# A decoder layer with attention, retention and experts: the factor gate over row sum sent through DRAM as rows, not turned by TensorE

## The chip, the cores and the metric

One core of a Trainium2 chip. The metric is the device time of one execution in microseconds (us). The kernel before takes 481.53 us, the median of three runs (481.04 to 483.76).

## The reference

The input x holds 8 batches of 256 tokens of width 128, in f32; ctx has the same shape. Three parts are computed, each added to x:

```
x = x + attention(layernorm(x))      # 16 heads of 64, causal; each head's result times sigmoid(x @ Wg), then @ Wout
x = x + retention(layernorm(x), ctx) # 16 heads of 8, decayed causal products of ctx with itself
x = x + experts(layernorm(x))        # top 3 of 12 experts per token, 128 -> 512 -> 128, gelu
```

The change is about one factor in the attention. With P the unnormalized exponentials of a head, sum(P) their sum over a row and g the sigmoid gate of that token and head, the head's result is (P @ V) * g / sum(P). There is one such factor g / sum(P) for each token and head.

## The kernel before, in words

Everything runs in f32 on one core. The attention goes through the 8 batches (b) one after the other, and within a batch through 8 pairs of heads (s = 0 to 7). For each engine the order of its instructions is written out by hand, and semaphores join the engines; an engine that waits holds up all that stands behind the wait in its own order.

The work is a pipeline of steps, one step for each pair. In step s of batch cur:

- PE (TensorE) makes the scores of pair s (`scores`, L905), the queries and keys of pair s+1 (`qk_of`, L885), turns the exponentials of pair s-1 (`turn`, L928) and multiplies the turned exponentials of pair s-2 with V (`weigh`, L945).
- DVE (VectorE) works out the factor of pair s-1 (`ratio`, L1296), the row maxima of pair s (`maxima`, L1286) and scales the result of pair s-2 (`scale_out`, L1306).
- ACT (ScalarE) copies queries and keys out, takes the exponentials of pair s with their row sums (`probs`, L710), and copies the turned exponentials of pair s-1 out of PSUM (`pT_out`, L720).

Pair 1 is an exception: its `ratio` stands at the end of step 1. Between these lie the pieces of the other layers, for the batch before (prev) and the one before that (older): output projection, retention, norms, routing to the experts. POOL (GpSimd) makes the retention's products (`kv`, L535), rotates queries and keys (L497 to L502), and sends each token of a finished batch to its experts' rows in DRAM by indirect DMA (`send`, L569).

The factor before the change: `rr` is the reciprocal of the row sums, 128 x 4 (L1302). L1303 multiplies it with the gate and spreads it to `rg`, 128 x 256, tokens on the partitions. But P @ V comes out of PE with tokens along the free axis (`ob`), so the factor has to be turned: L942 turns `rg` by two 128 x 128 transposes into the last 128 columns of the two PSUM banks `tb`, whose other 384 columns hold the turned exponentials. `pT_out` copies all 512 columns of each bank, and `scale_out` (L1308) multiplies `ob` with those columns of `pT`.

SP (SyncE) is used for DMA alone. Its order before: all inputs and weights at the start (L365 to L378, the experts' weights among them: `wup_all` in one DMA of 3 MB, `wdn_all` in 12 of 256 KB), then one load of `ctx_b` per batch (L383), then in the last batch the padding of the experts' rows (L408 to L410, a loop of 12 DMAs of 390 KB, each with its address read from `pad_row`), then the loads of the experts' tiles (`load`, L386).

The experts work on 35 tiles of gathered token rows, with buffers for 6. Tiles 0 to 6 are planned and loaded in the last attention batch, tiles 7 to 9 after it, and tile 10 (the constant NEXT) is the first that needs the final counts of the last batch. `turn_tokens` (L1117) is PE's first work on a tile and waits for its load. In PE's order the turn of tile 0 stands inside the last `turn` of the attention (L939), and that of tile n+1 ahead of the up projection of tile n (L1200). Rows that no token fills must hold padding before a tile with such rows is loaded; before, `begin` on POOL (L576) waits for the padding.

Of the kernel before, what the change touches and what calls it, by code (L numbers as in the profile page):

```python
# [10 lines left out]
I32 = mybir.dt.int32  # L11
# [28 lines left out]
CAP = N + SLOTS  # L40
PAD = 2 * S + SLOTS
ROWS = E * CAP + SLOTS
# [12 lines left out]
MAX8 = 8  # L55
LGW = E + MAX8


# [27 lines left out]
def decoder(nc, x, ctx, norm_w, wq, wkv, wout, wg, f_wg, f_wup, f_bup, f_wdown, f_bdown, tables, out):  # L86
    with ExitStack() as stack:
# [52 lines left out]
        rr = sb("rr", [P, T, 2])  # L140
        rg = sb("rg", [P, 2, T, P])
        oT = sb("oT", [P, PAIRS, T, P])
# [43 lines left out]
        packed = sb("packed", [P, T, TOPK, ROW])  # L186
        padding = sb("padding", [P, PAD // P, ROW])
        count = sb("count", [P, E])
# [98 lines left out]

        LAST_CHAIN = 3

        def score_bank(w, h):  # L290
# [3 lines left out]
        def score_place(w, h):  # L294
# [68 lines left out]
        def _(sp):  # L363
# [9 lines left out]
            sp.dma_start(bup_rows[:, :], f_bup.rearrange("e (c p) -> (e c) p", p=P)).then_inc(ld_wo, 16)  # L373
            sp.dma_start(bdn_sb[:, :, :], f_bdown.rearrange("(a e) d -> a e d", a=1).broadcast_to([P, E, D])).then_inc(ld_bd, 16)

            sp.dma_start(wup_all[:, :, :], f_wup.rearrange("e d n -> d e n")).then_inc(ld_up, 16)
            for e in range(E):
                sp.dma_start(wdn_all[:, e, :, :], f_wdown[e].rearrange("(c p) d -> p c d", p=P)).then_inc(ld_dn, 16)  # L378

            ctx_v = ctx.rearrange("b (t p) d -> b p t d", p=P)  # L380
            with sp.Fori(0, B - 1) as i:
                sp.wait_ge(p_kv, at((i, 1), T, 0))
                sp.dma_start(ctx_b[:, :, :], ctx_v[bass.ds(i + 1, 1)].rearrange("a p t d -> p (a t) d")).then_inc(ld_ctx, 16)  # L383
# [23 lines left out]
            sp.wait_ge(v_pad, 1)  # L407
            with sp.Fori(0, E) as i:  # L408
                r = sp.value_load(pad_row[0:1, bass.ds(i, 1)], min_val=0, max_val=E * CAP - PAD)
                sp.dma_start(xs[bass.ds(r, PAD), :].rearrange("(a p) w -> p a w", p=P), padding[:, :, :]).then_inc(padded, 16)  # L410
            sp.wait_ge(v_first, 1)
# [32 lines left out]
        def _(pool):  # L444
# [32 lines left out]
            pool.memset(padding[:, :, D + 1:ROW], 0.0).then_inc(tables_ready, 1)  # L477
            pool.iota(padding[:, :, D:D + 1].bitcast(I32), [[0, PAD // P], [0, 1]], base=SKIP, channel_multiplier=0).then_inc(tables_ready, 1)

# [3 lines left out]
            pool.wait_ge(tables_ready, 7)  # L483
            pool.dma_start(xs[E * CAP:ROWS, :].rearrange("(a p) w -> p a w", p=P), padding[:, 0:SLOTS // P, :]).then_inc(dispatched, 16)
            pool.memset(spare_p[:, :], 0.0)
# [89 lines left out]
            def begin(b):  # L575
                if b == B - 2:  # L576
                    pool.wait_ge(padded, E * 16)
# [88 lines left out]
        def _(act):  # L666
# [152 lines left out]
            def up_high(n):  # L819
                table, k = place_of(n)  # L820
                if n == BIG:
                    act.wait_ge(v_plan, 2)
                if n == 0:
                    act.wait_ge(v_first, 1)
                    act.wait_ge(ld_up, 16)
# [43 lines left out]
        def _(pe):  # L869
# [58 lines left out]
            def turn(b, s):  # L928
                pe.wait_ge(a_P, at(b, PAIRS, s + 1))

                wait(pe, a_PT, at(b, PAIRS, s))
                if s == 1:
                    pe.wait_ge(v_V, at(b, 2, 2))
                    pe.wait_ge(a_V, at(b, 2, 2))
                for h in range(2):
                    for k in range(BLOCKS):
                        pe.transpose(tb[h][:, k * P:(k + 1) * P], p_sb[:, s % 2, h, k * P:(k + 1) * P], ident[:, :])  # L937
# [270 lines left out]
        def _(dve):  # L1208
            for k, shift in enumerate((INPUT_SHIFT, RESIDUAL_SHIFT)):
                dve.memset(unshift[:, k:k + 1], -0.5 * shift * float(np.log(2.0)))  # L1210
            dve.memset(ones[:, :], 1.0).then_inc(consts_v, 1)
            dve.memset(base[:, E:E + 1], float(E * CAP))
            dve.memset(lg[:, :, E:LGW], NEG).then_inc(consts_v, 1)
# [46 lines left out]

            CHAIN = 32
            sent = [0]
# [33 lines left out]
            def ratio(b, s, link):  # L1296
                if s == 0:
                    dve.wait_ge(a_ge, at(b, 1, 1))
                    link(dve.tensor_scalar(gate1[:, :, :], gexp[:, :, :], 1.0, None, ALU.add))
                    link(dve.reciprocal(gate[:, :, :], gate1[:, :, :]))  # L1300
                dve.wait_ge(a_P, at(b, PAIRS, s + 1))
                link(dve.reciprocal(rr[:, :, :], total[:, s % 2, :, :]))  # L1302
                dve.tensor_tensor(rg[:, s % 2, :, :].rearrange("p t (h d) -> p t h d", h=2), bc(rr[:, :, :], 3, DH),  # L1303
                                  bc(gate[:, :, 2 * s:2 * s + 2], 3, DH), ALU.mult).then_inc(v_rg, 1)

            def scale_out(b, s):  # L1306
                dve.wait_ge(pe_PV, at(b, PAIRS, s + 1))
# [379 lines left out]
            for s in range(2, PAIRS):  # L1687
                if s == 2:
                    dve.wait_ge(v_filled, B - 1)
                    dve.tensor_copy(pad_row[:, :], filled[:, :]).then_inc(v_pad, 1)  # L1690
                step(b, b - 1, None, None, s, link)
# [82 lines left out]
```

## Time and profile before

| | |
|---|---|
| median of 3 runs | 481.53 us (481.04 to 483.76) |
| profiled execution: its own time | 485.56 us |
| profiled execution: span from first to last instruction | 483.7 us |
| PE busy | 446.8 us, 92% |
| DVE busy | 365.7 us, 76% |
| ACT busy | 335.8 us, 69% |
| POOL busy | 247.9 us, 51% |
| mean granted TensorE clock | 0.968 |

The attention fills the time to about 350 us, eight batches with some 40 us each in the middle; the experts' tiles fill the rest. A clock of 1.00 is the full 2.4 GHz, 0.5 is 1.2 GHz. PE's loads of weights (PEld) lie beside its products, and a busy PE is not a PE at its peak. Idle time of an engine is put down to the instruction that released it.

### The profile page before, as it was taken

What the parts mean: (1) busy time and instruction counts of PE and PEld (TensorE: products, weight loads), DVE (VectorE), ACT (ScalarE), POOL (GpSimd) and SP (SyncE); (2) the same over time, 40 slices, a digit from 0 to 9 for tenths busy, and PEclk for the clock granted to TensorE, in tenths of its full rate; (3) what the DMA queues carried; (4) which work ended last, traced back from release to release, by engine and by line L of the source; (5) the groups of instructions that cost most, each with busy time, mean ns of one, the idle gap of its engine ahead of it and who ended that gap; (6) DMA issues with size and microseconds to landing.
All of it is one profiled execution on the core that took longest, in us unless ns stands there. A gap on an engine that the chain in (4) does not pass through costs nothing.

```text
span 483.7 us, 12430 instructions
## 1 busy us (share of the span) xinstructions
PE 446.8 (92%) x3664; PEld 375.8 (78%) x3664; DVE 365.7 (76%) x1225; ACT 335.8 (69%) x1041; POOL 247.9 (51%) x368
## 2 busy tenths in 40 slices
PE   6899999999999999999999999795987999999970
PEld 5677877887887887788788788563756999999970
DVE  3776678897897898889789789969477757765656
ACT  3899867876868877787686887554255767676650
POOL 5230043558268276555825827664383656676650
PEclk9999999999999999999999999978798999999995
DMA  8990000000000000000000000993001133222157
GB/s 264 369 284 15 0 3 1 0 27 14 2 16 22 6 16 17 11 0 27 17 0 22 17 6 20 213 191 88 23 23 44 48 104 89 75 75 63 56 149 205
DMA packets 43877, 31.68 MB, mean 66 GB/s; under 512 B 3795, under 2 KB 40071, under 8 KB 43840
## 3 DMA queue, kind: packets, MB, share of 16 engines
q1 hardware_dynamic: 39936, 24.22, 20.0%
q0 software_dynamic: 3472, 6.49, 4.2%
q10 hardware_dynamic: 432, 0.53, 0.4%
q8 instruction: 17, 0.28, 0.2%
q14 instruction: 20, 0.16, 0.1%
HBM read 18.91 MB, written 13.04 MB: 66 GB/s over the span
## 4 chain that ended last, share of the span: by engine, by line
PE 58%; POOL 12%; DVE 10%; issue 9%; ACT 5%; DMA 2%; SPq 2%; POOLq 0%; ACTq 0%; DVEq 0%
PE zb L882 7%; PE ob L953 6%; PE zb L1171 5%; PE sc L924 5%; PE ob L1171 5%; PE xb L1027 4%; PE xb L1002 3%; POOL tokens_by_expert L571 3%; POOL kv L535 3%; PE tb_a L937 3%; PE tb_b L937 2%; PE sc L882 2%; PE sc L1141 2%; SPq L432 2%; PE tb_a L882 2%
## 5 line engine op out<-in xcount | busy, mean ns | idle before, releaser
L638 POOL DMA_INDIRECT results_by_token<-y_sb,row_i x59 | 58.7, 995 | 35.2 <-DVE y_sb L1682 14.8
L708 ACT ACTIVATE qk<-zb 128x512 f32<-128x512 f32 x64 | 38.1, 595 | 50.2 <-PE zb L882 49.5
L715 ACT ACTIVATE p_sb<-sc,nmx 128x128 f32<-128x128 f32 x128 | 47.6, 372 | 20.7 <-DVE nmx L1290 20.2
L717 ACT ACTIVATE p_sb<-sc,nmx 128x256 f32<-128x256 f32 x128 | 61.7, 482 | 0.0
L558 POOL TENSOR_TENSOR spare_p<-tri 128x1 f32<-128x1 f32 x36 | 7.3, 201 | 105.5 <-DVE xn L1374 68.5
L953 PE MATMUL ob<-pT,v_sb 128*64 128x256 f32 (+1 forms) x512 | 58.4, 351 | 0.4 <-DVE oT L1308 0.4
L924 PE MATMUL sc<-qk 64*128 64x256 f32 (+1 forms) x512 | 57.9, 344 | 0.5 <-ACT qk L708 0.5
L571 POOL DMA_INDIRECT tokens_by_expert<-packed,slot_i x48 | 47.7, 993 | 8.9 <-issue 7.9
L924 PEld LDWEIGHTS sc<-qk 64*128 64x128 f32 x512 | 45.4, 191 | 3.7 <-ACT qk L708 0.6
L953 PEld LDWEIGHTS ob<-pT,v_sb 128*64 128x64 f32 x512 | 32.2, 141 | 20.2 <-issue 10.5
L1308 DVE TENSOR_TENSOR oT<-ob,pT 128x256 f32<-128x256 f32 x64 | 27.0, 422 | 25.7 <-PE ob L953 25.0
L1290 DVE TENSOR_REDUCE nmx<-sc 128x2 f32<-128x512 f32 x64 | 43.4, 679 | 0.0
L724 ACT ACTIVATE pT<-tb_a 128x512 f32<-128x512 f32 x64 | 39.4, 616 | 2.7 <-PE tb_b L942 2.7
L724 ACT ACTIVATE pT<-tb_b 128x512 f32<-128x512 f32 x64 | 39.9, 623 | 0.0
L1303 DVE TENSOR_TENSOR rg<-rr,gate 128x256 f32<-128x256 f32 x64 | 35.5, 554 | 2.2
L882 PE MATMUL zb<-xT_hi,wqk_hi 128*128 128x256 f32 x112 | 35.8, 320 | 0.0
L937 PE MATMUL tb_a<-ident,p_sb 128*128 128x128 f32 x192 | 31.9, 275 | 2.3 <-ACT pT L724 2.2
L815 ACT ACTIVATE hT<-sc,bup_sb 128x256 f32<-128x256 f32 (+1 forms) x72 | 26.0, 439 | 8.8 <-PE sc L1141 5.8
L1171 PE MATMUL zb<-wdn_all,hT 128*128 x248 | 30.7, 275 | 1.5 <-ACT hT L815 1.5
L882 PE MATMUL zb<-xT_hi,wqk_lo 128*128 128x256 f32 x112 | 31.5, 281 | 0.0
L937 PE MATMUL tb_b<-ident,p_sb 128*128 128x128 f32 x192 | 31.4, 273 | 0.0
L882 PE MATMUL zb<-xT_lo,wqk_hi 128*128 128x256 f32 x112 | 31.3, 279 | 0.0
(310 smaller groups left out, 1307.1 us busy)
## 6 DMA issues: line engine op xcount, KB each, us to landing
tokens_by_expert<-padding SPq DMA_DIRECT2D x12, 390.0 KB
xg<-tokens_by_expert SPq DMA_DIRECT2D x24, 130.0 KB, 2.2
wup_all<-in_L_ffn_Wup SPq DMA_DIRECT2D x1, 3072.0 KB, 15.6
wdn_all<-in_L_ffn_Wdown SPq DMA_DIRECT2D x12, 256.0 KB, 4.9
wkv_sb<-in_L_attn_Wkv SPq DMA_DIRECT2D x2, 512.0 KB, 6.4
ctx_b<-in_ctx SPq DMA_DIRECT2D x8, 128.0 KB, 2.0
out<-x_all SPq DMA_DIRECT2D x4, 256.0 KB, 3.4
results_by_token<-y_sb,row_i POOLq DMA_INDIRECT x59
```

Source lines behind the costliest of these rows:

```text
L571: pool.indirect_dma_start(out=xs, out_offset=bass.IndirectOffsetOnAxis(ap=slot_i[:, t, k:k + 1], axis=0), in_=packed[:, t, k, :], in_offse ...
L638: pool.indirect_dma_start(out=ys, out_offset=bass.IndirectOffsetOnAxis(ap=row_i[:, u, a:a + 1], axis=0), in_=y_sb[:, u, a, :], in_offset=None,
L708: act.activation(qk[:, :, :].rearrange("p h j -> p (h j)"), zb[:, :], ACT.Copy).then_inc(a_qk, 1)
L715: act.activation(p_sb[:, w, h, 0:P], sc[:, k, S:S + P], ACT.Exp, bias=nmx[:, w, 0, n:n + 1], accum_out=total[:, w, 0, h:h + 1])
L717: act.activation(p_sb[:, w, h, P:3 * P], sc[:, k, 0:S], ACT.Exp, bias=nmx[:, w, 1, n:n + 1], accum_out=total[:, w, 1, h:h + 1]).then_inc(a ...
L724: ins = act.activation(pT[:, s % 2, h, :], tb[h][:, :], ACT.Copy)
L882: ins = pe.matmul(o, lhs[l], rhs[m], start=(n == 0), stop=(last and n == 2), skip_group_check=True)
L924: ins = pe.matmul(sc[:, score_bank(w, h), o:o + n], qk[r, 0, t * P:(t + 1) * P], qk[r, 1, 0:n], start=False, stop=(t == 0), skip_group_che ...
L937: pe.transpose(tb[h][:, k * P:(k + 1) * P], p_sb[:, s % 2, h, k * P:(k + 1) * P], ident[:, :])
L953: ins = pe.matmul(ob[h * DH:(h + 1) * DH, t * P:S], v_sb[:, t, 2 * s + h, :], pT[:, s % 2, h, t * S:(2 + t) * P], start=(t == 0), stop=(t ...
L1171: ins = pe.matmul(ffn_out(n)[:, a * D:(a + 1) * D], hT[:, n % 2, k, a * P:(a + 1) * P], wdn_all[:, bass.ds(e, 1), k, :].rearrange("p a d - ...
L1290: dve.tensor_reduce(nmx[:, w, 1, :], sc[:, w:w + 2, 0:S], AX.X, ALU.max, negate=True).then_inc(v_nm, 1)
```

## The change

The factor is no longer turned by PE, except for the last pair of the last batch (`turned`). For the other 63 pairs DVE makes the product as a small table, 128 x 4 in a 128 x 32 tile of zeros (`scales`), and turns it in 32 x 32 blocks (`flipped`). SP stores that to DRAM (16 KB in pieces of 128 bytes), waits until the store has landed, and loads the four rows back by two DMAs, each broadcast over 64 partitions (`scaleT`, 64 KB each). `scale_out` waits for these two loads. PE's turn waits for no factor now, `pT_out` copies 384 columns of each bank, and it waits for the product of pair s-2 where it waited for its scaling.

In SP's order the store and the loads of a pair stand ahead of everything else of that step, so two things are moved. The experts' weights are issued in batch 0, after each pair's loads: the biases with pair 0, a quarter of `wup_all` (768 KB) with each of pairs 1 to 4, four DMAs of `wdn_all` (1 MB together) with each of pairs 5 to 7. The load of `ctx_b` for a batch stands behind the loads of pair 2 of that batch, and the loads of tiles behind pair 6 of the last batch.

The padding is cut from 768 rows per expert to 128 and moved: `pad_row` is made after the routing of the last batch (`route_c`), the 12 DMAs stand in SP's order between the loads of tiles 9 and 10, and the load of tile 10 waits for them. POOL waits for them no more.

```
-PAD = 2 * S + SLOTS
+PAD = P
...
+            def scale_row(b, s):
+                w = s % 2
+                sp.wait_ge(v_rg, at(b, PAIRS, s + 1))
+                wait(sp, row_in[w], at(b, 32 * (PAIRS // 2), 32 * (s // 2)))
+                sp.dma_start(scale_rows[w].rearrange("c (g j) -> g c j", j=FLIP), flipped[:, w, :]).then_inc(row_out[w], 16)
+                sp.wait_ge(row_out[w], at(b, 16 * (PAIRS // 2), 16 * (s // 2 + 1)))
+                wait(sp, v_norm, at(b, PAIRS, s - 1))
+                for h in range(2):
+                    row = scale_rows[w, h * T:(h + 1) * T, :].rearrange("(a t) i -> a (t i)", a=1)
+                    sp.dma_start(scaleT[h * DH:(h + 1) * DH, w, :], row.broadcast_to([DH, S])).then_inc(row_in[w], 16)
...
+            for b in range(B):
+                for s in range(PAIRS):
+                    if not turned(b, s):
+                        scale_row(b, s)
+                    if b == 0:
+                        weights(s)
+                    elif s == 2:
+                        sp.wait_ge(p_kv, b * T)
+                        sp.dma_start(ctx_b[:, :, :], ctx_v[b]).then_inc(ld_ctx, 16)
...
                     sp.wait_ge(dispatched, (1 + B * T * TOPK) * 16)
+                    sp.wait_ge(padded, E * 16)
...
             for n in range(EARLY, NEXT):
                 load(n)
+            sp.wait_ge(v_pad, 1)
+            with sp.Fori(0, E) as i:
+                r = sp.value_load(pad_row[0:1, bass.ds(i, 1)], min_val=0, max_val=E * CAP - PAD)
+                sp.dma_start(xs[bass.ds(r, PAD), :], padding[:, 0, :]).then_inc(padded, 16)
...
-                wait(act, v_norm, at(b, PAIRS, s - 1))
+                wait(act, pe_PV, at(b, PAIRS, s - 1))
+                n = (BLOCKS + turned(b, s)) * P
                 for h in range(2):
-                    ins = act.activation(pT[:, s % 2, h, :], tb[h][:, :], ACT.Copy)
+                    ins = act.activation(pT[:, s % 2, h, 0:n], tb[h][:, 0:n], ACT.Copy)
...
-                if b == B - 1 and s == PAIRS - 1:
+                if turned(b, s):
                     turn_tokens(0)
-                pe.wait_ge(v_rg, at(b, PAIRS, s + 1))
-                for t in range(T):
-                    ins = pe.transpose(tb[t][:, BLOCKS * P:], rg[:, s % 2, t, :], ident[:, :])
+                    pe.wait_ge(v_rg, at(b, PAIRS, s + 1))
+                    for t in range(T):
+                        ins = pe.transpose(tb[t][:, BLOCKS * P:], rg[:, t, :], ident[:, :])
...
+                wait(dve, row_out[s % 2], at(b, 16 * (PAIRS // 2), 16 * (s // 2)))
+                link(dve.tensor_tensor(scales[:, s % 2, 0:2 * T].rearrange("p (h t) -> p h t", t=T), rr[:, :, :].rearrange("p t h -> p h t"), g.rearrange("p t h -> p h t"), ALU.mult))
+                dve.transpose(flipped[:, s % 2, :], scales[:, s % 2, :]).then_inc(v_rg, 1)
...
+                    dve.wait_ge(row_in[s % 2], at(b, 32 * (PAIRS // 2), 32 * (s // 2 + 1)))
+                    by = scaleT[:, s % 2, :].rearrange("p (t i) -> p t i", t=T)
...
             route_c(b, link)
+            dve.tensor_copy(pad_row[:, :], filled[:, :]).then_inc(v_pad, 1)
```

## Rows read from the trace of the kernel before

**Rows 1.** Busy time by stretch: PE, PEld, DVE, ACT, POOL, clock, DMA share, GB/s.

```profile
130.00:170.00 40.00, 39.87 (x345) 32.34 (x345) 33.75 (x108) 31.07 (x104) 23.48 (x36) 1.00 0.04 13
```

**Rows 2.** Chain of work that ended last, 170 to 215 us: start, us, what.

```profile
174.03 4.11 POOL kv L535 x2
...
195.02 0.11 PE tb_a L942
...
208.28 0.11 PE tb_a L942
```

**Rows 3.** Timeline of DVE over one middle batch: start, us, instruction, idle ahead.

```profile
169.16 0.42 DVE L1308 TENSOR_TENSOR oT<-ob,pT 128x256 f32<-128x256 f32 x1 [0.95 <-PE ob L953]
...
170.49 0.18 DVE L1302 RECIPROCAL rr<-total 128x4 f32<-128x4 f32 x1
170.70 0.42 DVE L1303 TENSOR_TENSOR rg<-rr,gate 128x256 f32<-128x256 f32 x1
171.04 0.41 DVE L1289 TENSOR_REDUCE nmx<-sc 128x2 f32<-128x256 f32 x1
...
190.13 0.69 DVE L1356 TENSOR_TENSOR prod<-xb,qt 128x512 f32<-128x512 f32 x1 [0.69 <-POOL qt L502]
...
198.03 0.97 DVE L1303 TENSOR_TENSOR rg<-rr,gate 128x256 f32<-128x256 f32 x1
...
205.36 0.42 DVE L1308 TENSOR_TENSOR oT<-ob,pT 128x256 f32<-128x256 f32 x1
```

**Rows 4.** DMA issues: what, queue, count, KB each, median us from issue to landing.

```profile
xg<-tokens_by_expert SPq DMA_DIRECT2D x24, 130.0 KB, 2.2
...
xg<-tokens_by_expert SPq DMA_DIRECT2D x11, 65.0 KB, 1.8
...
fwg_sb<-in_L_ffn_Wg SPq DMA_DIRECT2D x1, 6.0 KB, 6.6
```

**Rows 5.** Busy time by stretch while weights load, columns as in rows 1.

```profile
20.00:22.00 2.00, 2.00 (x15) 1.36 (x13) 1.30 (x3) 1.29 (x6) 1.38 (x3) 1.00 1.06 389
...
30.00:32.00 2.00, 1.91 (x17) 1.59 (x15) 1.97 (x7) 2.00 (x8) 0.19 (x1) 1.00 1.12 298
```

**Rows 6.** Timeline of DVE in batch 0: factor of pair 2, scaling of pair 7.

```profile
26.68 0.43 DVE L1303 TENSOR_TENSOR rg<-rr,gate 128x256 f32<-128x256 f32 x1
...
52.08 0.42 DVE L1308 TENSOR_TENSOR oT<-ob,pT 128x256 f32<-128x256 f32 x1 [1.00 <-PE ob L953]
```

**Rows 7.** Timelines of DVE, POOL and PE in the last batch.

```profile
304.98 0.42 DVE L1303 TENSOR_TENSOR rg<-rr,gate 128x256 f32<-128x256 f32 x1
...
307.78 0.74 POOL L497 TENSOR_TENSOR kq<-ctx_b,tab 128x256 f32<-128x256 f32 x1
...
334.72 0.42 DVE L1303 TENSOR_TENSOR rg<-rr,gate 128x256 f32<-128x256 f32 x1
...
339.63 0.38 PE L1125 MATMUL sc<-ident,xg 128*128 128x128 f32 x2
```

**Rows 8.** SP's queue: address load by duration (min/median/max), then DMA issues in time.

```profile
L409 SPq TENSOR_LOAD <-pad_row x12: 347/482/534, 300.3 to 319.9; - x12
...
301.23 9.00 SPq L410 DMA_DIRECT2D tokens_by_expert<-padding  x6
...
385.73 0.37 SPq L405 DMA_DIRECT2D xg<-tokens_by_expert  x1
```

**Rows 9.** Timelines of DVE (end of the last routing) and PE (turn of tile 10).

```profile
375.27 0.16 DVE L1424 TENSOR_SCALAR result_row<-result_row 128x6 int32<-128x6 int32 x1
...
393.98 0.27 PE L1125 MATMUL sc<-ident,xg 128*128 128x128 f32 x1
```

**Rows 10.** Chain of work, two down projections of the same size, columns as in rows 2.

```profile
362.20 1.79 PE zb L1171 x16
...
369.73 2.92 PE ob L1171 x16
```

More of the change, by code:

```diff
@@ L56 @@
 LGW = E + MAX8
+FLIP = 32
 def retention_tables():
@@ L140, in decoder @@
         rr = sb("rr", [P, T, 2])
-        rg = sb("rg", [P, 2, T, P])
+        rg = sb("rg", [P, T, P])
+        scales = sb("scales", [P, 2, FLIP])
+        flipped = sb("flipped", [P, 2, FLIP])
+        scaleT = sb("scaleT", [P, 2, S])
         oT = sb("oT", [P, PAIRS, T, P])
@@ L186, in decoder @@
         packed = sb("packed", [P, T, TOPK, ROW])
-        padding = sb("padding", [P, PAD // P, ROW])
+        padding = sb("padding", [P, HALVES, ROW])
         count = sb("count", [P, E])
@@ L288, in decoder, with turned @@
         LAST_CHAIN = 3
+        UP_PART, DOWN_PART = E // 4, E // 3
+        def turned(b, s):
+            return isinstance(b, int) and b == B - 1 and s == PAIRS - 1
         def score_bank(w, h):
@@ L300, in decoder @@
             sem(n) for n in ("ld_x", "ld_xs", "ld_wq", "ld_wk", "ld_wv", "ld_wo", "ld_n", "ld_g", "ld_tab", "ld_bd", "ld_ctx", "ld_up", "ld_dn", "stored"))
+        row_out, row_in = ([sem(f"{name}{w}") for w in range(2)] for name in ("row_out", "row_in"))
         ld_e = [sem(f"ld_e{u}") for u in range(DEPTH)]
@@ L328, in decoder @@
         xs = nc.dram_tensor("tokens_by_expert", (ROWS, ROW), F32, kind="Internal").ap()
+        scale_rows = nc.dram_tensor("scale_rows", (2, FLIP, P), F32, kind="Internal").ap()
         ys = nc.dram_tensor("results_by_token", (TOPK * N, D), F32, kind="Internal").ap()
@@ L373, in _ @@
             sp.dma_start(bup_rows[:, :], f_bup.rearrange("e (c p) -> (e c) p", p=P)).then_inc(ld_wo, 16)
[L374 to L378, printed above, removed]
-            ctx_v = ctx.rearrange("b (t p) d -> b p t d", p=P)
@@ L381, in _ @@
-            with sp.Fori(0, B - 1) as i:
-                sp.wait_ge(p_kv, at((i, 1), T, 0))
-                sp.dma_start(ctx_b[:, :, :], ctx_v[bass.ds(i + 1, 1)].rearrange("a p t d -> p (a t) d")).then_inc(ld_ctx, 16)
+            def scale_row(b, s):
[8 more added lines that the diff above has]
+                    sp.dma_start(scaleT[h * DH:(h + 1) * DH, w, :], row.broadcast_to([DH, S])).then_inc(row_in[w], 16)
@@ new lines, in weights @@
+            def weights(s):
+                if s == 0:
+                    sp.dma_start(bdn_sb[:, :, :], f_bdown.rearrange("(a e) d -> a e d", a=1).broadcast_to([P, E, D])).then_inc(ld_bd, 16)
+                elif s < 5:
+                    e = slice((s - 1) * UP_PART, s * UP_PART)
+                    sp.dma_start(wup_all[:, e, :], f_wup[e].rearrange("e d n -> d e n")).then_inc(ld_up, 16)
+                else:
+                    for e in range((s - 5) * DOWN_PART, (s - 4) * DOWN_PART):
+                        sp.dma_start(wdn_all[:, e, :, :], f_wdown[e].rearrange("(c p) d -> p c d", p=P)).then_inc(ld_dn, 16)
@@ L404, in load @@
                     sp.wait_ge(dispatched, (1 + B * T * TOPK) * 16)
+                    sp.wait_ge(padded, E * 16)
                 sp.dma_start(xg[:, u, 0:halves(n), :], xs[bass.ds(r, halves(n) * P), :].rearrange("(a p) w -> p a w", p=P)).then_inc(ld_e[u], 16)
[L407 to L410, printed above, removed]
             sp.wait_ge(v_first, 1)
@@ L477, in _ @@
             pool.memset(padding[:, :, D + 1:ROW], 0.0).then_inc(tables_ready, 1)
-            pool.iota(padding[:, :, D:D + 1].bitcast(I32), [[0, PAD // P], [0, 1]], base=SKIP, channel_multiplier=0).then_inc(tables_ready, 1)
+            pool.iota(padding[:, :, D:D + 1].bitcast(I32), [[0, HALVES], [0, 1]], base=SKIP, channel_multiplier=0).then_inc(tables_ready, 1)
             pool.affine_select(out=upto[:, :, :], in_=upto[:, :, :], compare_op=ALU.is_ge, fill=0.0, base=0,
@@ L483, in _ @@
             pool.wait_ge(tables_ready, 7)
-            pool.dma_start(xs[E * CAP:ROWS, :].rearrange("(a p) w -> p a w", p=P), padding[:, 0:SLOTS // P, :]).then_inc(dispatched, 16)
+            pool.dma_start(xs[E * CAP:ROWS, :].rearrange("(a p) w -> p a w", p=P), padding[:, :, :]).then_inc(dispatched, 16)
             pool.memset(spare_p[:, :], 0.0)
@@ L824, in up_high @@
                     act.wait_ge(v_first, 1)
-                    act.wait_ge(ld_up, 16)
+                    act.wait_ge(ld_up, 16 * (E // UP_PART))
                 if n == EARLY:
@@ L936, in turn @@
                     for k in range(BLOCKS):
[L937 to L938 removed]
+                        ins = pe.transpose(tb[h][:, k * P:(k + 1) * P], p_sb[:, s % 2, h, k * P:(k + 1) * P], ident[:, :])
+                if turned(b, s):
                     turn_tokens(0)
[L940 to L942 removed]
+                    pe.wait_ge(v_rg, at(b, PAIRS, s + 1))
+                    for t in range(T):
+                        ins = pe.transpose(tb[t][:, BLOCKS * P:], rg[:, t, :], ident[:, :])
                 ins.then_inc(pe_T, 1)
@@ L1211, in _ @@
             dve.memset(ones[:, :], 1.0).then_inc(consts_v, 1)
+            dve.memset(scales[:, :, :], 0.0)
             dve.memset(base[:, E:E + 1], float(E * CAP))
@@ L1259, in _ @@
             first_scale(0, 0, T)
-            CHAIN = 32
+            CHAIN = 40
             sent = [0]
@@ L1689, in _ @@
                     dve.wait_ge(v_filled, B - 1)
-                    dve.tensor_copy(pad_row[:, :], filled[:, :]).then_inc(v_pad, 1)
                 step(b, b - 1, None, None, s, link)
```

14 lines of the change are left out of this document (8 added, 6 removed).

## The prediction

> **What bounds the kernel now.** I read the busy time by stretch first. In a middle batch PE is busy 39.87 of 40 us, DVE 33.75 [rows 1]: by that alone PE sets the pace, and whatever is taken off it comes back whole. Then I read the chain of work over one batch period (170 to 210 us) to test this. Of the eight pairs' turns of the factor in that period only three lie on the chain, from the one at 195.02 us to the one at 208.28 [rows 2]; each has two transposes of 0.11 us, one row for either bank. In the other half of the batch the chain runs over POOL's products (4.11 us in one piece) [rows 2] and DVE. DVE's timeline says the same: from the scaling at 169.16, for which it had waited 0.95 us on PE, up to its wait for POOL's `qt` at 190.13 it has hardly a pause [rows 3]. So PE, DVE with POOL, and PE again take turns as the bound; PE is full in the other half because its work there is about as long, not because others wait for it. Last I read SP's queue and the first work on tile 10, because the change puts new waits into SP's order.
>
> **Taken off PE.** Two transposes per pair, 2 x 0.11 = 0.22 us, for 63 pairs: 13.9 us of PE time. What counts is the share on the chain: three pairs of eight, 0.66 us per batch. The pairs in the DVE half give nothing; PE then waits for DVE's next product instead. ACT copies a quarter fewer columns, but ACT is not on that part of the chain: nothing.
>
> **DVE.** Out goes the spread product: from its start to that of the next instruction 0.34 us (170.70 to 171.04). In come a 128 x 4 product and a turn of 128 x 32. An instruction of 128 x 4 takes 0.21 us from start to start, its link included (170.49 to 170.70) [rows 3]. The turn is not in the trace: between nothing and the 0.34 us of the 256-element product; I take 0.14, since 32 columns are nearer to the small row. That is 0.35 for 0.34. Two more semaphore waits per pair I put at 0.2 us per batch, between nothing and 0.5 (an estimate: a tenth of the small instruction for each wait of the pairs on DVE's half). Per batch 0.66 - 0.2 gives 0.45 us, for batches 1 to 6 2.7 us, for the last batch 0.4. Bounds: a loss of 2 us if the turn costs 0.34, a gain of 12.3 (56 pairs x 0.22) if PE is the bound everywhere.
>
> **The way through DRAM.** A 65 KB load lands 1.8 us after its issue, a 130 KB one 2.2 [rows 4]. Store 2.0, wake-up 0.1, second load issued 0.4 after the first and landing in 1.8: 4.4 us with SP's first wake-up. The shortest time from factor to scaling in the middle batch is 198.03 + 0.97 to 205.36, 6.36 us [rows 3]. The loads are in time by 2 us there; cost nothing. DVE's other work and PE's next products are the cover.
>
> **Weights in batch 0.** Here this cover is gone. A 6 KB load behind larger ones in SP's queue took 6.6 us [rows 4], so a store queued behind weights waits for them, and SP waits for the store before it issues the next loads and weights. Weights flow at 389 GB/s (`wup_all`) and 298 (`wdn_all`) [rows 5]: 768 KB take 2.05 us, 1 MB 3.6. One round of SP is then 1.6 us (the landing without its data), 0.95 for three issues and a wake-up, and the data: 4.6 with `wup_all`, 6.15 with `wdn_all`. The pairs come 3.7 us apart. The factor of pair 2 starts at 26.68 [rows 6]; its store, held a little by the first quarter, lands at 29.2. Three rounds of 4.6 and two of 6.15 put the store of pair 7 at 55.3 and its rows at 57.6. DVE scales that pair at 52.08 now [rows 6]. Batch 0 ends 5.5 us later, its own saving swallowed. Bounds: nothing if stores don't queue, 9 if PE's clock falls in the gaps as well.
>
> **Last batch.** The load of `ctx_b` now goes behind pair 2, whose factor starts at 304.98 [rows 7]: store landed at 307.4, two loads issued, `ctx_b` issued at 308.3 and there at 310.4. POOL takes it up at 307.78 now, 2.6 us earlier. DVE is the late one there and POOL's absence frees its port, so I take 0.4 of 0 to 2.6. The tile loads go behind pair 6 (factor at 334.72): store landed 337.1, row loads, address, issue at 338.6, tile 0 there at 340.8. PE turns it at 339.63 [rows 7]: 1.2 us late, on the chain (0 to 3).
>
> **Padding.** SP's loop took 9.00 us for six issues, the last 0.37: 1.73 us a turn, with issues that never stalled, so the instructions of the loop set it (the address load alone 0.48) and smaller DMAs don't shorten it [rows 8]. `pad_row` now follows the routing that ends at 375.43 [rows 9], so it is ready at 375.6; first issue 1.1 later, eleven more turns: 395.8; landed 397.8; tile 10 issued then (now 385.73 [rows 8]) and landed at 400.0. PE wants it at 393.98 [rows 9] and has nothing it may do before: 6.0 us lost, and all later tiles with them. A down projection took 2.92 us after a PE wait, 1.79 without one [rows 10], which I put down to the granted clock: 1.1 more. Bounds: 0 to 8.5. Nothing is gained by the smaller padding, for no engine waits for it now.
>
> The Trainium skill (DMA: Bandwidth & Descriptors, Latency and other measured facts) gives the load of a register from a tensor a floor of about 0.6 us. The trace has 0.48 [rows 8]; by the page the stall of tile 10 would be 1.4 us longer, by the row it is 6.0, and the row decides.
>
> **Sum.** 5.5 (batch 0) - 2.7 + 0.4 + 1.2 - 0.4 + 6.0 + 1.1 = 11.1 us. The profiled execution took 485.56 us, 4.0 above the median; 485.6 becomes 496.7, and the median 481.5 becomes **492.6 us**.
>
> **Rivals.**
> - *Faster: PE is the bound throughout.* For it speaks its 39.87 of 40 us; against it the chain and DVE's 20 us without a pause. It gains 12.3 us in place of 3.1: with the forecast's costs (14.2) 483.4, with the lower half of them (7) 476. It decides once the costs stay under 9.9 us. Chance 0.15 for faster by this, and 0.10 that gain and costs meet within 0.5% (2.4 us), about what a measurement of this kernel can tell from no change.
> - *The padding is hidden.* If the loop turns at 1.2 us, tile 10 lands as PE asks: 492.6 - 7.1 = 485.5, slower still. Against it: 1.73 in six unstalled issues. Chance 0.12.
> - *The rows are late in every round.* With 4.0 us for the store, the way is 6.4 us, the whole 6.36 of cover; batch 0's five rounds grow by 2.0 each: 502.6. The trace has no store in pieces of 128 bytes. Chance 0.08. The Trainium skill (DMA: Bandwidth & Descriptors, Specifications) wants transfers in pieces of 512 bytes or more and says that smaller ones are read, modified and written; no run here shows it.
> - The change doesn't do what it says: PE frees time that only becomes waiting. That is the forecast's half of the batch, and not priced again.
>
> The forecast has 0.55. Range 480 to 503: up to the late rows, down into PE as the bound. Chances: faster 0.15, same 0.10, slower 0.75.
>
> **What would show it.** Right: no L942 in the middle batches, a period shorter by about 0.5 us, not 1.8; in batch 0 DVE's scaling of pairs 4 to 7 idle on a DMA; twelve padding issues 1.7 us apart from 376 on, and PE idle some 6 us ahead of the turn of tile 10. Wrong: a period shorter by 1.5 us or more, scalings in batch 0 that wait for PE alone, or a tile 10 that is there in time.

## The result, and the profile after

The changed kernel takes 506.4 us (median of 10 runs, 501.96 to 508.31) against 483.8 us for the kernel before, measured beside it: a ratio of 1.046 (95% interval 1.042 to 1.051). The profiled execution took 504.97 us with a span of 503.2, against 485.56 and 483.7: 19.5 us more, where the prediction's sum had 11.1. So it is slower, as forecast, but above the range of 480 to 503.

To place the difference I took the start of DVE's scaling (the instruction that writes `oT`) for each pair in both traces and subtracted.

| stretch | predicted, us | measured, us |
|---|---|---|
| batch 0, to pair 1 of batch 1 | +5.5 | +15.35 |
| from there to pair 0 of batch 7 (six batches) | -2.7 | -6.6 |
| last batch, to the scaling of pair 7 | +1.2 | +5.4 |
| the rest: routing, padding, experts | +7.1 | +5.4 |
| sum | +11.1 | +19.5 |

The signs all hold. The forecast is too small by 9.9 us for batch 0 and by 4.2 for the last batch, and its gain in the middle is too small by 3.9. The last two rows are less certain than the others: two more profiled kernels whose attention is that of the kernel before (experiments 5 and 9; 5 also moves the padding out of the last batch) took 2.1 and 2.3 us less than it for that batch.

**Batch 0.** The timeline of SP's queue in the changed kernel (start, duration, line, what is issued):

```profile
26.16 0.59 SPq L402 DMA_DIRECT2D wup_all<-in_L_ffn_Wup  x1
27.16 0.57 SPq L390 DMA_DIRECT2D scale_rows<-flipped  x1
31.73 1.10 SPq L395 DMA_DIRECT2D scaleT<-scale_rows  x2
32.89 0.58 SPq L402 DMA_DIRECT2D wup_all<-in_L_ffn_Wup  x1
33.57 0.57 SPq L390 DMA_DIRECT2D scale_rows<-flipped  x1
...
52.02 2.23 SPq L405 DMA_DIRECT2D wdn_all<-in_L_ffn_Wdown  x4
54.35 0.57 SPq L390 DMA_DIRECT2D scale_rows<-flipped  x1
58.54 1.36 SPq L395 DMA_DIRECT2D scaleT<-scale_rows  x2
59.94 2.23 SPq L405 DMA_DIRECT2D wdn_all<-in_L_ffn_Wdown  x4
62.27 0.57 SPq L390 DMA_DIRECT2D scale_rows<-flipped  x1
...
75.48 0.56 SPq L390 DMA_DIRECT2D scale_rows<-flipped  x1
77.45 1.10 SPq L395 DMA_DIRECT2D scaleT<-scale_rows  x2
```

Read the time from a store to the row loads behind it: 4.57 us with 768 KB of `wup_all` ahead in the queue (27.16 to 31.73), 1.97 us with nothing ahead (75.48 to 77.45). A round of SP lasts 6.41 us with `wup_all` (27.16 to 33.57) and 7.92 with `wdn_all` (54.35 to 62.27). Pairs came 3.7 us apart before, so every round falls further behind. Behind every issue of weights the next store goes out 0.1 us later (33.47 to 33.57, 54.25 to 54.35): in these rounds SP waits for nothing but its own store to land. DVE's timeline shows the waits in brackets; the last row answers to 52.08 in [rows 6]:

```profile
41.81 0.42 DVE L1352 TENSOR_TENSOR oT<-ob,scaleT 128x256 f32<-128x256 f32 x1 [4.22 <-DMA scaleT<-scale_rows]
47.73 0.42 DVE L1352 TENSOR_TENSOR oT<-ob,scaleT 128x256 f32<-128x256 f32 x1 [3.04 <-DMA scaleT<-scale_rows]
54.14 0.42 DVE L1352 TENSOR_TENSOR oT<-ob,scaleT 128x256 f32<-128x256 f32 x1 [4.04 <-DMA scaleT<-scale_rows]
62.66 0.42 DVE L1352 TENSOR_TENSOR oT<-ob,scaleT 128x256 f32<-128x256 f32 x1 [6.67 <-DMA scaleT<-scale_rows]
69.78 0.43 DVE L1352 TENSOR_TENSOR oT<-ob,scaleT 128x256 f32<-128x256 f32 x1 [4.65 <-DMA scaleT<-scale_rows]
```

PE then idles behind DVE, and the granted clock falls: busy time by stretch (PE, PEld, DVE, ACT, POOL, clock, DMA share, GB/s) has 0.76 and 0.66 in two windows of batch 0. The third row, of a middle batch, answers to [rows 1]: PE is still nearly full there, at 39.33 of 40 us, though the two transposes are gone.

```profile
43.00:50.00 7.00, 5.39 (x38) 4.24 (x34) 3.79 (x24) 4.50 (x18) 0.00 (x0) 0.76 0.54 160
...
60.00:70.00 10.00, 6.86 (x30) 4.88 (x32) 2.55 (x9) 3.45 (x13) 0.00 (x0) 0.66 0.56 152
...
130.00:170.00 40.00, 39.33 (x338) 31.08 (x338) 33.85 (x117) 30.41 (x107) 23.07 (x38) 1.00 0.17 43
```

**Middle batches.** The scaling of pair 0 recurs after 39.03 us, and after 40.17 in the kernel before, whose two rows stand first:

```profile
102.47 0.42 DVE L1308 TENSOR_TENSOR oT<-ob,pT 128x256 f32<-128x256 f32 x1
...
142.64 0.42 DVE L1308 TENSOR_TENSOR oT<-ob,pT 128x256 f32<-128x256 f32 x1
```

```profile
116.87 0.42 DVE L1352 TENSOR_TENSOR oT<-ob,scaleT 128x256 f32<-128x256 f32 x1
...
155.90 0.42 DVE L1352 TENSOR_TENSOR oT<-ob,scaleT 128x256 f32<-128x256 f32 x1 [0.18 <-PE ob L986]
```

**Last batch.** One row each from the timelines of SP, POOL, DVE and PE, one chain:

```profile
317.25 1.52 SPq L416 DMA_DIRECT2D ctx_b<-in_ctx  x1
...
320.68 0.71 POOL L531 TENSOR_TENSOR kq<-ctx_b,tab 128x256 f32<-128x256 f32 x1 [4.24 <-DMA ctx_b<-in_ctx]
...
325.76 0.69 DVE L1399 TENSOR_TENSOR prod<-xb,qt 128x512 f32<-128x512 f32 x1 [5.96 <-POOL qt L536]
...
326.51 0.80 PE L1060 MATMUL xb<-kv_hi,tri_r 128*128 128x512 f32 x1 [6.66 <-DVE prod L1399]
```

`ctx_b` is issued behind pair 2's rows, POOL waits for it and makes `qt` late, DVE waits for `qt`, and PE for DVE's product. In the kernel before, `ctx_b` was there, and DVE went from its maxima straight into that product at 313.94. In a middle batch POOL takes up `ctx_b` only some 23 us behind its issue (issued at 160.66, taken up at 183.77), so the same place in SP's order costs nothing there.

**Padding.** SP's queue, then PE's timeline; the first two rows answer to [rows 8], the third to [rows 9]:

```profile
391.18 17.91 SPq L450 DMA_DIRECT2D tokens_by_expert<-padding  x12
...
410.62 28.55 SPq L439 DMA_DIRECT2D xg<-tokens_by_expert  x13
...
412.84 0.69 PE L1158 MATMUL sc<-ident,xg 128*128 128x128 f32 x2 [5.69 <-DMA xg<-tokens_by_expert]
413.32 1.91 PE L1174 MATMUL tb_a<-xgT_full,wq_sb 128*128 128x256 f32 x4
```

Twelve issues in 17.9 us, then the load of tile 10, and PE idle for 5.69 us. The first up products behind it take 1.91 us for what took 1.03 before (at 394.19), at a granted clock of 0.50, the lower level (1.2 GHz), from 412 to 416 us.

### The profile page after: what moved, and what is told of

Read it like the earlier page. It is cut to its first block, busy times and chain, and to the rows that moved or that the text cites. A ratio compares the mean times of both kernels' runs of the same rounds, so it can differ in the third digit from the quotient of the medians.

```text
span 503.2 us, 12691 instructions
## 1 busy us (share of the span) xinstructions
PE 442.2 (88%) x3538; PEld 368.2 (73%) x3538; DVE 358.5 (71%) x1289; ACT 324.1 (64%) x1041; POOL 241.6 (48%) x368
## 4 chain that ended last, share of the span: by engine, by line
PE 50%; DVE 16%; DMA 12%; issue 8%; SPq 8%; ACT 4%; POOL 1%; DVEq 1%; ACTq 0%; POOLq 0%
DMA scale_rows<-flipped 7%; PE zb L915 7%; PE ob L986 5%; PE xb L1035 5%; PE xb L1060 4%; PE sc L957 4%; PE zb L1204 4%; PE ob L1204 3%; DVE nmx L1324 3%; DVE scales L1342 2%; PE sc L915 2%; PE tb_a L915 2%; PE tb_b L915 2%; SPq L395 2%; PE tb_a L970 2%
## 5 line engine op out<-in xcount | busy, mean ns | idle before, releaser
L670 POOL DMA_INDIRECT results_by_token<-y_sb,row_i x59 | 58.8, 997 | 41.6 <-DVE y_sb L1725 13.2
L957 PE MATMUL sc<-qk 64*128 64x256 f32 (+1 forms) x512 | 59.4, 349 | 0.5 <-ACT qk L740 0.5
L1352 DVE TENSOR_TENSOR oT<-ob,scaleT 128x256 f32<-128x256 f32 x63 | 26.5, 421 | 41.0 <-DMA scaleT<-scale_rows 27.1
L957 PEld LDWEIGHTS sc<-qk 64*128 64x128 f32 x512 | 47.0, 194 | 3.3 <-ACT qk L740 0.6
L951 PE MATMUL sc<-mask,pick 64*128 64x128 bf16 x256 | 22.7, 225 | 12.9 <-ACT p_sb L749 12.8
L757 ACT ACTIVATE pT<-tb_a 128x384 f32<-128x384 f32 x64 | 32.6, 510 | 1.0
L757 ACT ACTIVATE pT<-tb_b 128x384 f32<-128x384 f32 x64 | 33.1, 518 | 0.0
L1399 DVE TENSOR_TENSOR prod<-xb,qt 128x512 f32<-128x512 f32 x30 | 20.6, 687 | 15.9 <-PE xb L1060 8.3
L1035 PE MATMUL xb<-wout_sb,oT 128*128 128x128 f32 x256 | 31.3, 283 | 0.3 <-DVE filled L1446 0.3
```

Source lines behind the costliest of these rows:

```text
L670: pool.indirect_dma_start(out=ys, out_offset=bass.IndirectOffsetOnAxis(ap=row_i[:, u, a:a + 1], axis=0), in_=y_sb[:, u, a, :], in_offset=None,
L757: ins = act.activation(pT[:, s % 2, h, 0:n], tb[h][:, 0:n], ACT.Copy)
L957: ins = pe.matmul(sc[:, score_bank(w, h), o:o + n], qk[r, 0, t * P:(t + 1) * P], qk[r, 1, 0:n], start=False, stop=(t == 0), skip_group_che ...
L1035: ins = pe.matmul(xb[:, t * P:(t + 1) * P], oT[:, s, t, :], wout_sb[:, s, :], start=(t == 0 and s == 0), stop=(s == PAIRS - 1), skip_group ...
```

## Experiments

Ten kernels ran. Each is the changed kernel, or the kernel before, with one part edited, and the last joins four edits.

**1. The weights out of batch 0.**

```diff
-                    if b == 0:
+                    if b == 0 and s == 0:
                         weights(s)
-                    elif s == 2:
+                    if 1 <= b <= 6 and s % 2:
+                        piece((b - 1) * 4 + s // 2)     # 256 KB: wup of one expert, then wdn
+                    if b > 0 and s == 2:
```

> The 6 MB of up and down weights leave batch 0 and go, 256 KB at a time, behind every second pair's rows in batches 1 to 6; nothing else differs from the changed kernel. Theory A (a store queued behind weights in SP's queue waits for them): DVE's scaling waits on DMA in batch 0 fall from 26.7 us to under 3, pair 7 of batch 0 is scaled at 52 to 54 us instead of 69.8, and the profiled execution falls by 13 to 16 us from 504.97, to 489 to 492. Theory B (the way through DRAM is by itself too long for batch 0, where pairs come 3.7 us apart: a round of store, two loads and wake-ups of 3.9 us or more): DMA waits of 8 us or more stay, about 498. Theory C (the weights hold up the rows wherever they go): batches 1 to 6 lose what batch 0 gains, about 505.

Measured: profiled 490.25 us, median 489.8, ratio to the kernel before 1.012 (1.007 to 1.017). The groups of waits ahead of `oT` in this kernel (us, times):

```profile
  PE ob L995: 20.8, 27
  DMA scaleT<-scale_rows: 1.3, 2
```

They were 27.1 us on the DMA in 8 cases in the changed kernel. Pair 7 of batch 0 is scaled at 50.82, not 69.78, and that is 1.26 us earlier than before the change. Theory A holds, B and C fall: without weights ahead of it, the way through DRAM is hidden even where pairs come 3.7 us apart (one scaling of batch 0 waits 0.83 us for rows), and a piece of 256 KB behind every second pair of a middle batch costs nothing.

**2. A third of the size.** One piece behind each pair of batch 0 and the others later:

```diff
+                    if b == 0 and s > 0:
+                        piece(s - 1)
```

> One 256 KB piece of the weights behind each of pairs 1 to 7 of batch 0 (a third of 768 KB), the other 17 behind every second pair of batches 1 to 5. If a round of SP is fixed parts (landing 2.0, row loads 1.1, issues and wake-ups 0.8) and data at 389 GB/s plus some 0.85 us that the order in the queue adds, it is 5.4 us with 256 KB against pairs 3.7 us apart: pair 7 of batch 0 comes 6 to 9 us late against 17.7 in the changed kernel. If the data alone counts (0.7 us a piece), a round is 4.6 and pair 7 is 3 to 5 us late. If the cover of pairs takes a piece of this size, under 2.

Measured: 491.98 us in the one run. SP's queue:

```profile
26.15 0.59 SPq L411 DMA_DIRECT2D wup_all<-in_L_ffn_Wup  x1
27.03 0.57 SPq L390 DMA_DIRECT2D scale_rows<-flipped  x1
29.52 1.10 SPq L395 DMA_DIRECT2D scaleT<-scale_rows  x2
30.68 0.58 SPq L411 DMA_DIRECT2D wup_all<-in_L_ffn_Wup  x1
...
53.63 0.58 SPq L411 DMA_DIRECT2D wup_all<-in_L_ffn_Wup  x1
```

Six rounds from 26.15 to 53.63: 4.58 us each, and pair 7 is 5.1 us late. That is nearest the second case (data alone; 3 to 5 expected). It also sizes the term: 4.58 less 0.67 of data (256 KB at 389 GB/s) leaves 3.9 us of fixed parts, where the prediction had 2.55 (1.6 and 0.95). The data of 768 KB on top, 2.02, makes 5.9; the measured 6.41 leaves 0.5 that size does not explain.

**3. The same weights from another queue.**

```diff
-                    if b == 0:
-                        weights(s)
...
+                weights(s)      # in ACT's program, behind its step for pair s; act.dma_start
```

> The same weights at the same places in batch 0, but issued from ACT's queue. Theory A (the loss is the order of one queue): SP's rounds in batch 0 fall from 6.4 and 7.8 us to 4.5 or less, DVE's waits on DMA there to under 5 us; ACT pays 17 issues of some 0.55 us, 9 us, of which I expect 2 to 5 on the path: 492 to 495. Theory B (the 16 DMA engines are shared, whatever the queue): store and rows stay as late as they are, 503 to 508.

Measured: profiled 490.24, median 492.8, ratio 1.022 (1.016 to 1.029). SP's queue in batch 0:

```profile
31.75 0.56 SPq L390 DMA_DIRECT2D scale_rows<-flipped  x1
34.44 1.09 SPq L395 DMA_DIRECT2D scaleT<-scale_rows  x2
35.62 0.56 SPq L390 DMA_DIRECT2D scale_rows<-flipped  x1
38.90 1.09 SPq L395 DMA_DIRECT2D scaleT<-scale_rows  x2
40.08 0.56 SPq L390 DMA_DIRECT2D scale_rows<-flipped  x1
```

ACT's issue of the weights in the first of these rounds:

```profile
32.45 0.37 ACTq L771 DMA_DIRECT2D wup_all<-in_L_ffn_Wup  x1
```

From pair 2 on, store to row loads takes 2.3 to 3.7 us here against 4.2 to 4.6, rounds 3.4 to 4.9 against 6.3 to 8.0, and pair 7 is 3.7 us late against 17.7. So taking the weights out of SP's order removes most of the loss, and theory B falls. The five rounds from pair 2's row loads to pair 7's are shorter by 13.2 us (21.6 against 34.8). Half of that, 6.7, is SP's own time for issuing the weights (0.68 us for each quarter of `wup_all`, 2.33 for four DMAs of `wdn_all`), which ACT now spends; the other 6.4 is the shorter wait for the stores. Waits of 12.1 us in 9 cases remain, more than theory A's 5, so it is not all of it: a store still takes 0.3 to 1.7 us over the undisturbed 1.97. The Trainium skill (DMA: Bandwidth & Descriptors, Queues, rings and completion order) says that SP and ACT each have a ring of their own on the same 16 engines, and that an engine goes round between the rings that have work. The trace fits both halves, with 3.0 to 3.7 us for a store while `wdn_all` flows by ACT's queue, between the undisturbed 1.97 and the 4.2 in SP's own. It doesn't prove them: ACT issues the weights 0.4 to 0.9 us behind the store, SP issued them 0.7 to 2.3 us ahead of it, so this run changes the order in time together with the queue.

**4. The padding loop written out.**

```diff
-            with sp.Fori(0, E) as i:
-                r = sp.value_load(pad_row[0:1, bass.ds(i, 1)], min_val=0, max_val=E * CAP - PAD)
+            for e in range(E):
+                r = sp.value_load(pad_row[0:1, e:e + 1], min_val=0, max_val=E * CAP - PAD)
```

> The padding loop written out, twelve constant addresses of the row number instead of a loop register. Theory A (the instructions of the loop set the 1.6 us from one issue to the next): issues 1.0 us apart or less, tile 10 lands before PE asks for it at 407.2, its 5.7 us of PE idle and 1.9 us of low clock go: 497 to 498. Theory B (loading the address or the DMA itself sets the pace): issues stay 1.6 us apart, 505.

Measured: profiled 501.52, median 501.2, ratio 1.036 (1.030 to 1.042). SP's queue and PE's turn of tile 10:

```profile
391.77 12.91 SPq L450 DMA_DIRECT2D tokens_by_expert<-padding  x12
...
409.62 0.38 PE L1158 MATMUL sc<-ident,xg 128*128 128x128 f32 x2
```

The first and last issue start 12.6 us apart in this kernel (391.77 and 404.35), 17.6 in the changed one (391.2 and 408.8): over eleven steps 1.14 in place of 1.60 us. PE no longer waits for tile 10. Theory A holds as to the cause, though the issues did not come down to 1.0. Only 3.45 us of the 7.5 expected came off the profiled time, for a reason outside the padding. Busy time from 384 to 388 us, the down projection in the last routing, in this kernel and then in the changed one:

```profile
384.00:388.00 4.00, 4.00 (x23) 3.94 (x23) 3.05 (x17) 2.14 (x3) 1.07 (x3) 0.50 0.37 96
```

```profile
384.00:388.00 4.00, 3.75 (x31) 3.51 (x31) 3.49 (x21) 2.64 (x5) 1.08 (x3) 1.00 0.39 99
```

The granted clock is 0.50 here and 1.00 there, and the down projection takes 3.76 and 2.05 us; in the kernel before it was 2.92 [rows 10], between the two. The code of that stretch is the same in the three. The changed kernel's profile is the odd one: the same down projection takes 3.68 to 3.78 us in seven of the other eight profiled kernels derived from it, and 2.59 in the eighth. By the medians, 506.4 and 501.2, the edit is worth 5.2 us.

**5. The padding part alone, in the kernel before**, without rows through DRAM:

```diff
-PAD = 2 * S + SLOTS
+PAD = P
...
-            sp.wait_ge(v_pad, 1)
-            with sp.Fori(0, E) as i:
...
+            sp.wait_ge(v_pad, 1)
+            with sp.Fori(0, E) as i:
...
             sp.wait_ge(v_plan, 1)
             for n in range(NEXT, TILES):
```

> The kernel before with the padding part of the change alone: 128 rows per expert, issued behind the final counts, no rows through DRAM. Theory A (tile 10 waits for twelve turns of the loop): PE idles 5 to 6.5 us ahead of the turn of tile 10, with up to 1.9 us of low clock behind it, 490 to 494 against 485.6 of the profiled kernel before, ratio 1.011 to 1.017. Theory B (in the changed kernel it is late only because SP is late with everything): tile 10 in time, 484 to 486.

Measured: profiled 488.58, median 487.9, ratio 1.010 (1.006 to 1.013). Its turn of tile 10:

```profile
394.49 0.44 PE L1124 MATMUL sc<-ident,xg 128*128 128x128 f32 x2 [3.38 <-DMA xg<-tokens_by_expert]
```

The padding costs something by itself, but below theory A's bounds: a wait of 3.4 us, 0.98% of 483.3 or 4.7 us in the median. The loop turns in 1.54 us (its issues start from 373.5 to 390.4, eleven steps), not in the 1.73 that I had read for DMAs of 390 KB. PE asks for tile 10 at 391.1 here, 2.9 us earlier than in the profiled kernel before.

**6. `ctx_b` behind pair 1's rows.**

```diff
-                    elif s == 2:
+                    elif s == 1:
                         sp.wait_ge(p_kv, b * T)
```

> The load of ctx_b goes behind pair 1's rows instead of pair 2's, in every batch. Theory A (in the last batch POOL waits for ctx_b, DVE for POOL's qt, PE for DVE's product): POOL's 4.2 us of idle at 316 to 321 and DVE's 6.0 us go, the last batch is 4 to 5 us shorter, 500 to 501; other batches as they are. Theory B (the last batch loses by its tile load and by clock): under 1 us gained, 504 to 505. Theory C (SP now waits for POOL's products in the middle batches, pair 2's rows come late): slower, 507 or more.

Measured: profiled 502.16, median 503.7, ratio 1.043 (1.038 to 1.048). POOL and DVE in the last batch:

```profile
316.19 0.74 POOL L531 TENSOR_TENSOR kq<-ctx_b,tab 128x256 f32<-128x256 f32 x1
...
322.32 0.68 DVE L1399 TENSOR_TENSOR prod<-xb,qt 128x512 f32<-128x512 f32 x1
```

Both waits are gone, pair 3 of the last batch is 4.0 us earlier than in the changed kernel, pair 7 4.4. Theory A holds for the mechanism. Of the 4.4 us 2.8 reach the end. Behind it lies the routing, where the down projection is the slow one again:

```profile
380.28 3.77 PE L1204 MATMUL ob<-wdn_all,hT 128*128 x16
```

It takes 3.77 us at a granted clock of 0.50 (380 to 384), and 2.05 at 1.00 in the changed kernel's profile; the difference is as large as the 1.6 us that don't reach the end.

**7. Tile 0 ahead of pair 6's rows.**

```diff
+                    if b == B - 1 and s == PAIRS - 2:
+                        sp.wait_ge(v_first, 1)
+                        load(0)
                     if not turned(b, s):
                         scale_row(b, s)
```

> Only the load of tile 0 is moved, ahead of pair 6's rows in SP's order in the last batch. Theory A (PE and DVE wait for tile 0 behind pair 6's rows): PE's 1.95 us of idle ahead of the turn of tile 0 at 353.4 goes, 1.5 to 2 us off the end of the last batch. Theory B (other late work stands behind it): pair 7's scaling moves by less than 0.5 us. Against it: pair 6's rows go later by 2.4 us.

Measured: 502.46 us in the one run. PE's turn of tile 0, without a wait and at full clock; in the changed kernel it stood at 353.36, took 0.69 us and had waited 1.95:

```profile
353.26 0.38 PE L1160 MATMUL sc<-ident,xg 128*128 128x128 f32 x2
```

From pair 4's scaling to pair 7's takes 8.55 us (348.07 to 356.62) against 12.77 (345.40 to 358.17): 4.2 us less, twice the 1.5 to 2 expected. The wait itself is half of it. The rest goes with the clock, granted at 0.83 from 350 to 356 us here and at 0.50 from 348 to 356 there: pair 6's value product took 0.87 us here and 1.55 there. This is one run, and the clock differs between runs of unchanged code; but the same stretch takes 11.3 to 12.8 us in all seven profiles with tile 0 behind pair 6's rows, and 8.6 and 9.2 in the two with it ahead (this one and experiment 10), so the move is worth 2.1 us at the least.

**8. PE's turns put back.** The two transposes per pair return to PE, of the identity, and nobody reads them:

```diff
+                else:
+                    for t in range(T):
+                        ins = pe.transpose(tb[t][:, BLOCKS * P:], ident[:, :], ident[:, :])
                 ins.then_inc(pe_T, 1)
```

> The changed kernel, with the two transposes per pair put back on PE (of the identity, into the same banks; nobody reads them, and ACT still copies three blocks). Theory A (the 1.1 us per batch come from PE's two transposes alone): the period of batches 2 to 6 goes from 39.1 back to 40.2 us, the run to 511 or 512. Theory B (they come from ACT's shorter copies and from DVE): the period stays at 39.1 to 39.3. In between, the prediction's three pairs of eight: 0.66 us from PE, period 39.8.

Measured: 511.92 us in the one run. Pair 0 of batches 2 and 3:

```profile
118.82 0.42 DVE L1355 TENSOR_TENSOR oT<-ob,scaleT 128x256 f32<-128x256 f32 x1
...
158.82 0.42 DVE L1355 TENSOR_TENSOR oT<-ob,scaleT 128x256 f32<-128x256 f32 x1
```

The period over four batches is 40.00 us, against 39.11 in the changed kernel and 40.23 before. So PE's two transposes are worth 0.89 us per batch, and the other 0.22 comes from the rest of the change (ACT's copies of three blocks in place of four are one candidate, and the wait for DVE's factor, which the turns put back don't have, is another; neither was tried by itself). Theory A is nearest, though not the whole.

**9. The weights spread out in the kernel before**, as a control: do the later weights alone explain a gain?

```diff
-            sp.dma_start(wup_all[:, :, :], f_wup.rearrange("e d n -> d e n")).then_inc(ld_up, 16)
...
                 sp.dma_start(ctx_b[:, :, :], ctx_v[b:b + 1].rearrange("a p t d -> p (a t) d")).then_inc(ld_ctx, 16)
+                if b <= 6:
+                    for k in range((b - 1) * 4, b * 4):
+                        piece(k)
```

> The kernel before with the weights alone spread over batches 1 to 6 (four pieces of 256 KB behind each load of ctx_b). Theory A (the gain of the repaired kernel is that of the change, 1.1 us per batch): the weights cost the kernel before nothing where they are; pair 7 of batch 0 is scaled within 0.5 us of 52.08, the time within 1 us of that of the kernel before. Theory B (batch 0's part of the gain, 1.1 us, comes from moving the weights): pair 7 at 50.9 to 51.3, 484 to 484.5. Theory C (most of it comes from there): 480 or less.

Measured: median 482.4, ratio 0.997 (0.994 to 1.000). Pair 7 of batch 0 is scaled at 52.05 (52.08 before), and all pairs up to batch 7 within 0.1 us of the kernel before. Theory A holds for batches 0 to 6; its last batch is 2.3 us shorter in the profiled run, which the code doesn't explain, and on the whole the ratio says no more than same or a little faster.

**10. Four repairs together**, the edits of 1, 4, 6 and 7 in one kernel:

> Four repairs together: weights 256 KB at a time in batches 1 to 6, padding written out, ctx_b behind pair 1, and the load of tile 0 ahead of pair 6's rows. If the four losses are separate and add up, then 15 us (weights), 3.4 to 7.7 (padding), 3 to 4.5 (ctx_b) and 1.2 to 2 (tile 0) come off 505: profiled 476 to 481, 1 to 1.5% under the kernel before (ratio 0.985 to 0.99), the rest being the 1.1 us per batch that PE's shorter turns give. Rival: the losses overlap (clock, the same wait of PE): 483 to 487, no faster than before.

Measured: median 476.75, profiled span 474.9, ratio to the kernel before 0.985 (0.982 to 0.988). The losses were separate, and they add up: by the medians, experiments 1, 4, 6 and 7 take off 16.6, 5.2, 2.7 and (one run) 3.9 us, 28.4 in all, and together they take off 29.7. So this version is faster than both kernels, though than the kernel before by 1.5% alone. PE waits 0.99 us for tile 10, DVE 1.4 us for rows in all:

```profile
385.52 0.44 PE L1169 MATMUL sc<-ident,xg 128*128 128x128 f32 x2 [0.99 <-DMA xg<-tokens_by_expert]
...
  DMA scaleT<-scale_rows: 1.4, 2
```

## Why the prediction was right in sign and wrong in size

- **Which way, and where: right.** Batch 0, the tile and `ctx_b` loads behind rows, and the padding loop are the places that lose; the middle batches gain. Experiments 1, 4, 6 and 7 remove each loss by itself.
- **The step that failed: SP's round in batch 0, above all its issues.** "One round of SP is then 1.6 us (the landing without its data), 0.95 for three issues and a wake-up, and the data: 4.6 with `wup_all`, 6.15 with `wdn_all`." The mechanism held (stores wait behind weights), but the term came to 15.35 us in place of 5.5. A round is 6.4 and 7.7 to 8.0. With `wup_all` the store takes 4.5 us to the row loads, where the sum has 3.65, and the issues behind it take 1.84 with their gaps (31.73 to 33.57), where it has 0.95. With `wdn_all` the store takes 4.2 in place of 5.2, but the issues 3.5 and 3.7 (58.54 to 62.27): there are six, not three, for a step sends four DMAs of `wdn_all` behind the two row loads. The five rounds from pair 2's row loads to pair 7's took 34.8 us in place of 26.1; of these 8.7 us the issues make 8.0, the landings 0.7. The store of pair 2 was late by another 2.5 (31.73, not 29.2), since the first quarter held it for all of 4.57 us and not "a little", and pair 7's rows by 0.9. That is the whole way from 5.5 to 17.7 us at pair 7, of which 2.35 are won back by pair 1 of batch 1. The bound of 9 us was kept for a falling clock and did not cover it; the clock did fall, but SP waited for no engine that it slows. I had taken an issue of 0.37 us from the padding and a landing of 1.8 from a plain 65 KB load. The broadcast row loads take 1.09 for two to issue and land in 2.6.
- **The cover in a steady batch: right.** With 1.97 us for the store and SP's wake-up, 0.5 to the second issue and 2.6 of landing, the way is 5.1 us, not 4.4, and still under 6.36 [rows 3]; behind 85.6 us no scaling of the changed kernel waits for rows. The rival with rows late in every round falls.
- **PE's share on the chain: too small.** Three pairs of eight, 0.66 us, were counted from the chain; experiment 8 measures 0.89, as much as four pairs of 0.22. The two waits on DVE for which I took off 0.2 per batch can't be seen in the period, and 0.22 came on top. But the rival "PE is the bound throughout" (1.76 per batch) falls too: PE gives half of the freed time, and the period is 1.1 us shorter, between the 0.5 and the 1.8 that the prediction named as signs for and against it.
- **DVE's new instructions: right.** The row product and the 32x32 turn take 0.33 us from start to start (296.18, 296.38, then the maxima at 296.51), for 0.34 before.
- **`ctx_b`: mechanism right, size wrong.** "DVE is the late one there" holds for the kernel before, where DVE goes on without a pause. I took 0.4 out of a bound of 2.6; POOL lost 4.24 and DVE 5.96. The bound was set by when POOL started before, and the load was to land 5.0 us behind the issue of pair 2's store (305.4 to 310.4); it took 6.5 (314.15 to 320.68), since the two row loads take 1.1 us to issue and the load itself 1.52. The choice of 0.4 failed too. In the kernel before, DVE was later than `qt` by 1.1 us alone (`qt` done at 312.81, the product at 313.94), so the rest of POOL's delay went through: counted from pair 0's scaling, the product came 3.1 us later than before. DVE did its work ahead of it faster while POOL stood still (its `xn` pair took 0.48 us, 1.78 before), but that is of no use to an engine that then waits for `qt`.
- **Tile 0: wait 1.95 us against 1.2,** and with the clock behind it 2.1 to 4.2 (experiment 7).
- **Padding: mechanism right, the number in part by luck.** PE's idle is 5.69 us against 6.0. But the loop turns in 1.60 us (391.18 to 408.75, eleven steps), not 1.73, so smaller DMAs did shorten it, and that alone takes 1.4 us off the forecast. Most of it was made good because the routing ran at full clock in this one profile (experiment 4), so that PE came to tile 10 49.0 us behind pair 7's scaling, not 49.9 as in the kernel before. In the kernel before, the same part alone gives 3.38 (experiment 5): the wait is the difference of two long paths, and moves with the clock of the routing. The rival in which it is hidden was to need 1.2 us a turn; experiment 4, with 1.14, is that case, and tile 10 is in time.

## What to carry to other kernels

Keep a short transfer on which an engine waits out from behind long ones in its queue, unless the round has time to spare (256 KB behind every second pair of a middle batch cost nothing). Price a loop with a round trip by the round (store, wake-up, data, and every issue: four DMAs in place of one cost SP 2.2 us against 0.6) and compare that with the period of its consumer; if it is longer, the loss counts once for each round. Before a transfer is moved behind another in one queue, look up who takes it first in each batch, the hand-written last one above all: `ctx_b` was free in six batches and cost over 4 us in one.

## What was not expected of the hardware

- An issue on SP costs by its form: 0.33 us for a padding tile, 0.38 for a tile load, 0.56 for the store in 128-byte pieces, 1.09 for two broadcast row loads, 0.58 for a quarter of `wup_all` (medians). For `ctx_b` it was between 0.37 and 1.64, so the form isn't all.
- The store of 16 KB in pieces of 128 bytes lands and wakes SP in 1.97 us, no slower than larger loads (1.8 to 2.2, [rows 4]). The Trainium skill (DMA: Bandwidth & Descriptors, Specifications) holds that pieces under 512 bytes are read, modified and written; as a delay that does not show here.
- The granted clock of one stretch of unchanged code, the last routing, was 1.00, 0.71 (369 to 373 us in the kernel before) and 0.50 in three profiled runs; ahead of it PE had waited 0.78 us for DVE and 1.93 for ACT in the changed kernel. One down projection there ranges over 1.7 us (2.05 to 3.78 in the twelve profiles), so single profiles should not be compared more finely than that behind this point.
